# Keys and values in broadcast products, a reordered dispatch border, and a last batch in halves

**Trace summary.** The page is one execution under the profiler, slowest core; times in us unless marked ns, Lnnn a source line. Parts: engine busy times, 40 slices in busy tenths (PEclk is TensorE's granted clock), DMA queues, the critical chain, the costliest instruction groups (busy, mean ns, idle before and its releaser), DMA issues. The chain is left out here.

```text
span 296.1 us, 6937 instructions
## 1 busy us (share of the span) xinstructions
PE 279.1 (94%) x2131; PEld 241.8 (82%) x2131; DVE 240.2 (81%) x631; ACT 164.9 (56%) x398; POOL 169.8 (57%) x234
## 2 busy tenths in 40 slices
PE   8899999999999999999999889999999778999992
PEld 7668999999999999999998778887546557888881
DVE  3788999999999999999998566776685796899961
ACT  3355454555545656555555557766265553767664
POOL 3256888888988889888898420000100024777783
PEclk9999999999999999999999999999999689999998
DMA  6695053354433544424442107621000000233231
GB/s 194 128 327 202 3 155 81 122 162 143 141 93 118 143 155 128 120 95 139 142 130 69 35 20 224 197 78 52 4 0 2 0 2 20 87 93 89 92 106 56
DMA packets 19886, 30.70 MB, mean 104 GB/s; under 512 B 2579, under 2 KB 16278, under 8 KB 19862
## 3 DMA queue, kind: packets, MB, share of 16 engines
q1 hardware_dynamic: 19142, 29.55, 32.9%
q10 hardware_dynamic: 720, 0.85, 0.8%
HBM read 26.19 MB, written 4.20 MB: 103 GB/s over the span
## 5 line engine op out<-in xcount | busy, mean ns | idle before, releaser
L1258 POOL TENSOR_TENSOR shared<-shared,crec 128x512 f32<-128x512 f32 x16 | 16.9, 1058 | 40.4 <-DVE crec L1593 40.4
L1439 DVE TENSOR_TENSOR shared<-psum,A_i 128x384 f32<-128x384 f32 x64 | 32.5, 549 | 2.6 <-PE psum L611 1.9
L1231 POOL TENSOR_TENSOR shared<-shared 128x768 f32<-128x768 f32 x16 | 29.5, 1843 | 6.9 <-DVE shared L1439 6.9
L1225 POOL TENSOR_TENSOR shared<-shared 128x768 f32<-128x768 f32 x16 | 29.5, 1844 | 6.2 <-DVE shared L1390 5.7
L1439 DVE TENSOR_TENSOR shared<-psum,A_r 128x384 f32<-128x384 f32 x64 | 31.2, 549 | 0.3
L1233 POOL TENSOR_TENSOR shared<-shared 128x768 f32<-128x768 f32 x16 | 29.2, 1824 | 0.1
L719 PE MATMUL psum<-dft_i_sb,shared 128*128 128x128 f32 x192 | 25.5, 283 | 1.2 <-POOL shared L1231 0.6
L1043 ACT ACTIVATE shared<-psum,main_sb 128x256 f32<-128x256 f32 x48 | 19.2, 471 | 10.5 <-PE psum L691 10.5
L719 PEld LDWEIGHTS psum<-dft_i_sb,shared 128*128 128x128 f32 x192 | 22.6, 191 | 2.8 <-issue 1.5
L728 PE MATMUL psum<-dft_i_sb,shared 128*128 128x128 f32 x192 | 24.1, 275 | 0.0
L708 PE MATMUL psum<-main_sb,shared 128*128 128x128 f32 x192 | 24.1, 275 | 0.0
(11 more groups left out here) (213 smaller groups left out, 815.6 us busy)
## 6 DMA issues: line engine op xcount, KB each, us to landing
exp_sb<-experts SPq DMA_DIRECT2D x16, 768.0 KB, 4.5
x_sb<-x_scratch SPq DMA_DIRECT2D x24, 128.0 KB, 2.2
x_sb<-x SPq DMA_DIRECT2D x16, 128.0 KB, 2.1
x_scratch<-x_sb SPq DMA_DIRECT2D x16, 128.0 KB, 1.7
out<-shared SPq DMA_DIRECT2D x16, 128.0 KB, 1.7
xT_sb<-xT SPq DMA_DIRECT2D x14, 128.0 KB, 2.2
tokens_in<-x_scratch SPq DMA_DIRECT2D x8, 128.0 KB, 3.0
shared<-bias SPq DMA_DIRECT2D x4, 256.0 KB, 3.6
```

Of the source, the lines that this page charges most:

```text
L1225: tt(g_sb[:, :, :, :].rearrange("p c h n -> p c (h n)"), y_sb[:, :, :, :].rearrange("p c h n -> p c (h n)"), u_sb[:, pb, :, :], ALU.mult). ...
L1231: tt(Y_r[:, :, :], rr[:, :, :], ii[:, :, :], ALU.subtract).then_inc(s_Y, 1)
L1258: tt(cp[:, pb, :, :, :].rearrange("p c h (g s) -> p (c h g) s", s=S), ce[:, pb, :, :], crec[:, pb, :].unsqueeze(2).to_broadcast([P, 2 * H, ...
L1439: last = tt(o[:, q, :], bank[b + q][:, 0:CH], a[:, q, :], ALU.mult)
```

**Old kernel.**

| quantity | value |
|---|---|
| time, median of 3 runs (lowest to highest) | 296.7 us (296.7 to 296.88) |
| the profiled execution: its time, its span | 297.95 us, 296.1 us |
| TensorE busy | 279.1 us (94%) |
| VectorE busy | 240.2 us (81%) |
| ScalarE busy | 164.9 us (56%) |
| GpSimd busy | 169.8 us (57%) |
| mean granted TensorE clock, 230 to 240 us | 0.66 of full speed |

**Reference program.**

```python
def _L0_attn_ref(x, ...):                 # mixer
    u = silu(x @ u_w + u_b)
    v = silu(x @ v_w + v_b)               # 384 channels
    a = coefficients(position) * decay    # a small network of 4 layers
    out = irfft(rfft(a, 2n) * rfft(v, 2n))[:n]
    return (u * out) @ o_w + o_b

def _mha(q, k, v, Wq, bq, Wk, bk, Wv, bv, Wo, bo):   # 16 heads of 8
    scores = einsum('bqhd,bkhd->bhqk', q @ Wq + bq, k @ Wk + bk) / sqrt(8)
    return einsum('bhqk,bkhd->bqhd', softmax(scores), v @ Wv + bv) @ Wo + bo

def _L0_ffn_ref(x, slot_query, ...):
    o = slot_query + _mha(slot_query, x, x, d_...)    # dispatch: 16 slots per sequence
    h = layernorm(o) * e_ln_g + e_ln_b                # one expert per slot
    o = o + (silu(h @ W1 + b1) * silu(h @ Wg + bg)) @ W2 + b2
    return _mha(x, o, o, c_...)                       # combine: tokens look at the slots

x = layernorm(x + _L0_attn_ref(x))
x = layernorm(x + _L0_ffn_ref(x))
```

**Change tried.**

- Keys: the bias enters the keys' accumulator on TensorE by a product of the identity with a broadcast column, and each piece becomes one masked broadcast product on VectorE. The pieces' borders move from (0, 2, 8, 12, 16) to (0, 2, 6, 11, 16).
- Values: ScalarE adds the bias in one instruction, GpSimd spreads them in two products (batches 0 to 3, then 4 to 15).
- Queries: three pairs instead of two before the experts, one after them, and one in each of the first four combine steps.
- Border from the mixer to dispatch: first scores, biases and exponentials come earlier in their engines' orders; two dispatch steps of TensorE come before the last batch's output projection.
- Start: the slot scores (`dA`) move from the first mixer step to ahead of the spectrum products.
- End: the last batch is finished in two halves, each with its own statistics, normalisation (now on VectorE) and store.

```diff
-KEYS = (0, 2, 8, 12, 16)
-EARLY_Q = 2
+KEYS = (0, 2, 6, 11, 16)
+EARLY_B = 4
+EARLY_Q = 3
+TAIL_Q = 4
...
 (TensorE, start)
+            pe.wait_ge(s_dqb, 1)
+            blocks = dq_blocks[:, :, :].rearrange("p h s -> p (h s)")
+            mm(bank[4][:, 0:HS], slot("d_WkT"), blocks, start=True, stop=True)
+            for c in range(2):
+                last = mm(bank[4][:, HS + c:HS + c + 1], blocks[:, c * P:(c + 1) * P], slot("d_bk"),
+                          start=True, stop=True)
+            last.then_inc(s_dA, 1)
 
             pe.wait_ge(s_coef, 1)
             pe.wait_ge(l_t, 16)
+            pe.wait_ge(s_v, 1)
             for part in range(2):
                 for q in range(NQ):
                     if part == 1 and q == 0:
-                        pe.wait_ge(s_dqT, 1)
-                    if part == 1 and q == 1:
-                        pe.wait_ge(s_v, 1)
+                        pe.wait_ge(s_prep, 1)
...
 (TensorE, mixer step)
-                    if isinstance(t, int) and t == 0:
-                        slot_scores()
                 if isinstance(t, int) and t == B:
                     dispatch(0, 0, lambda k: k >= 0)
+                    pe.wait_ge(s_y, 2 * B)
+                    dispatch(0, 1, lambda k: k >= -1)
...
                     pe.wait_ge(s_u, t + 1)
+                    if isinstance(t, int) and t == B - 1:
+                        pe.wait_ge(s_prod, 4 * B)
+                        scores(0, 0)
                     pe.wait_ge(s_Y, 2 * t + 1)
...
                     if isinstance(t, int) and t == B - 1:
-                        pe.wait_ge(s_prod, 4 * B)
-                        scores(0, 0)
+                        scores(0, 1)
...
 (TensorE, experts)
-            for n in range(EARLY_Q):
-                queries(n, query_bank(n))
+            queries(0, query_bank(0))
+            queries(1, query_bank(1))
             for c in range(2):
                 pe.wait_ge(e_xn, c + 1)
-                if c == 1:
-                    pe.wait_ge(c_q, EARLY_Q)
                 nc.tensor.transpose(bank[6 + c][:, 0:P], exn[:, c, :], ident).then_inc(e_pe, 1)
...
+            queries(2, query_bank(2))
+            pe.wait_ge(c_q, 2)
...
             turn(1)
+            mm(bank[6][:, 0:S * B], ident, slot("c_bk").to_broadcast([P, S * B]), start=True, stop=False)
             down(3)
...
 (TensorE, combine)
-                    for n in queries_of(t):
+                    n = t + TAIL_Q
+                    if n < PAIRS:
...
+                if t == B + 1:
+                    turned(t, p)
+                if t == B + 2:
+                    pe.wait_ge(c_y, B - 3)
+                    pe.wait_ge(l_x1[1], 16 * PAIRS)
+                    for h in range(2):
+                        o = bank[last_bank(h)][:, 0:D]
+                        mm(o, ident, x1_in[:, 1, h * D:(h + 1) * D], start=True, stop=False)
+                        mm(o, ones_bf[:, :], row_parts[:, ROW_C:ROW_C + D], start=False, stop=False)
+                    pe.wait_ge(c_pT, B)
+                    pe.wait_ge(c_vo, B)
+                    for h in range(2):
+                        for c in range(2):
+                            final = mm(bank[last_bank(h)][:, 0:D], cPT[:, 1, c, h * P:(h + 1) * P], vo[:, 1, c, :],
+                                       start=False, stop=(c == 1))
+                        final.then_inc(c_ops, 1)
+                elif has(-3):
...
 (ScalarE)
+                if isinstance(t, int) and t == B:
+                    weights(0, 0)
                 if has(-1):
...
+                if isinstance(t, int) and t == B:
+                    dispatch(0, 0, lambda k: True)
                 if has(-2):
                     normalise(*later(j, p, -2))
...
-            for h in range(HT):
-                last = nc.scalar.activation(vb[:, :, h, :], bank[5][:, 0:S * B].rearrange("p (s b) -> p b s", b=B),
-                                            ACT.Identity, bias=bvm[:, h:h + 1], scale=const("tilemask")[:, h:h + 1])
-            last.then_inc(c_v, 1)
+            nc.scalar.activation(cvT[:, :, :], bank[5][:, 0:S * B].rearrange("p (s b) -> p b s", b=B), ACT.Identity,
+                                 bias=slot("c_bv")).then_inc(c_v, 1)
...
 (GpSimd)
+            pool.wait_ge(c_v, 1)
+            for b0, b1 in ((0, EARLY_B), (EARLY_B, B)):
+                tt(vb[:, b0:b1, :, :], cvT[:, b0:b1, :].unsqueeze(2).to_broadcast([P, b1 - b0, HT, S]),
+                   const("tilemask").unsqueeze(1).unsqueeze(3).to_broadcast([P, b1 - b0, HT, S]),
+                   ALU.mult).then_inc(c_vb, 1)
...
 (VectorE)
                 if isinstance(t, int) and t == B:
                     bias(0, 0)
+                    bias(0, 1)
                 if has(-1):
                     unfold(t)
...
-                for h in range(HT):
-                    last = ts(kb[:, b0:b1, h, :], heads, slot("c_bk"), const("tilemask")[:, h:h + 1], ALU.add, ALU.mult)
-                last.then_inc(c_kb, 1)
+                tt(kb[:, b0:b1, :, :], heads.unsqueeze(2).to_broadcast([P, b1 - b0, HT, S]),
+                   const("tilemask").unsqueeze(1).unsqueeze(3).to_broadcast([P, b1 - b0, HT, S]),
+                   ALU.mult).then_inc(c_kb, 1)
...
+                if t == B + 2:
+                    dve.wait_ge(c_mv, B - 1)
+                    dve.wait_ge(c_nb, B - 2)
+                    for h in range(2):
+                        dve.wait_ge(c_ops, B + h)
+                        nc.vector.bn_stats(st_sb[:, h, :], bank[last_bank(h)][:, 0:D]).then_inc(c_bn, 1)
...
+                    for h in range(2):
+                        dve.wait_ge(c_rstd, B + h)
+                        ts(y_out[:, 1, h, :], bank[last_bank(h)][:, 0:D], cmv[:, 1, h, 0:1], crstd[:, 1, h:h + 1],
+                           ALU.subtract, ALU.mult).then_inc(c_last, 1)
+                    return
```

More of the change, by code:

```diff
@@ L83, in out_bank, with last_bank @@
     return 5 + t % 3
-def queries_of(t):
-    return {0: (3,), 1: (4, 5), 2: (6,), 3: (7,)}.get(t, ())
 def query_bank(n):
-    return {0: 3, 1: 7, 2: 7, 3: 5, 4: 7, 5: 5, 6: 7, 7: 6}[n]
+    return {0: 3, 1: 2, 2: 1}.get(n, 5 if n % 2 == 0 else 7)
+def last_bank(h):
+    return (5, 2)[h]
 def later(j, p, k):
@@ L251, in build @@
         dqT = sb("dqT", [P, S])
-        dq_blocks = g_sb.rearrange("p c h n -> p (c h n)")[:, 2 * P:2 * P + HS].rearrange("p (h s) -> p h s", h=H)
+        dq_blocks = ir.rearrange("p q c -> p (q c)")[:, 0:HS].rearrange("p (h s) -> p h s", h=H)
         dA = sb("dA", [P, HS])
@@ L296, in build @@
         ones_f = sb("ones_f", [P, P])
-        bvm = sb("bvm", [P, HT])
+        cvT = A_i.rearrange("p q c -> p (q c)")[:, 0:B * S].rearrange("p (b s) -> p b s", s=S)
         kb, vb = (exp_sb.rearrange("p h f -> p (h f)")[:, k * B * HT * S:(k + 1) * B * HT * S].rearrange(
@@ L371, in build @@
         c_kb, c_vb, c_nb, c_nmean = sem("c_kb"), sem("c_vb"), sem("c_nb"), sem("c_nmean")
-        c_v = sem("c_v")
+        c_v, c_last = sem("c_v"), sem("c_last")
         c_qps, c_q, c_vops, c_vo = sem("c_qps"), sem("c_q"), sem("c_vops"), sem("c_vo")
@@ L475, in between @@
                     tokens(2)
+                    tokens(3)
             steps(sp, step, 4, 2, 0, B + 2, between)
-            tokens(3)
             for p in range(2):
@@ L490, in residuals @@
                 t = 2 * j + p
-                if has(-4):
+                if isinstance(t, int) and t == B + 3:
+                    for h in range(2):
+                        sp.wait_ge(c_last, h + 1)
+                        sp.dma_start(out[B - 1, :, h * D:(h + 1) * D], y_out[:, 1, h, :]).then_inc(st_out[1], 16)
+                elif has(-4):
                     sp.wait_ge(c_y, t - 3)
@@ L500, in _ @@
             for p in range(2):
-                sp.wait_ge(st_out[p], 16 * PAIRS)
+                sp.wait_ge(st_out[p], 16 * (PAIRS + p))
         @block.tensor
@@ L658, in step @@
                         pe.wait_ge(s_prod, 4 * t)
-                    if isinstance(t, int) and t == 1:
-                        pe.wait_ge(s_prep, 1)
                     pe.wait_ge(s_dhi, t + 1)
@@ L741, in step @@
                     final.then_inc(s_xtps, 1)
[L744 to L751, removed]
+            steps(pe, step, 4, 2, 0, B + 1)
             for t in range(2, B + 1):
-                if t == 3:
+                if t == 4:
                     step((B + 1) // 2, (B + 1) % 2, lambda k: k == -2)
@@ L830, in down @@
                 wait(pe, e_yc, g - 1)
+                if g == 1:
+                    pe.wait_ge(c_q, EARLY_Q)
                 if g == 0:
@@ L855, in keys_of @@
                 pe.wait_ge(e_o2, 2 * k + 2)
-                mm(bank[6][:, k * 2 * EG * B:(k + 1) * 2 * EG * B], slot("c_Wk"), pair(k), start=(k == 0),
+                mm(bank[6][:, k * 2 * EG * B:(k + 1) * 2 * EG * B], slot("c_Wk"), pair(k), start=False,
                    stop=(k == 1)).then_inc(e_pe, 1)
@@ L883, in _, with turned @@
             values_of(1)
+            pe.wait_ge(e_ugT, GROUPS)
```

(153 more changed lines are left out.)

4 lines of the change are left out of this document (removed).

**Predicted.** VectorE was taken as the bound at the start of combine, TensorE's waits for ScalarE at the border. Gains 5.5, 2.5 and 0.4 less losses 0.8 and 0.7 sum to 6.9 us, rounded down: 290.0 us, between 286.8 and 293.5.

**After the run.** Faster: a run takes 2.5% less time than it did.

The changed kernel takes 289.62 us (median of 9 runs, lowest 289.14) beside 296.79 us for the kernel before on the same chip: ratio 0.9753, 95% interval 0.9739 to 0.9768, which is 7.3 us (6.9 to 7.7) of 296.7. Executions that took over 1.5% longer than the fastest of their kernel are left out of the ratios, and of the medians given for the experiments. The profiled executions differ by more, 287.4 us of span against 296.1. That execution of the kernel before is a long one: its mean granted TensorE clock was 0.984, while other executions of it, at 0.994 to 0.997, had spans of 294.3 to 295.3 us. So what follows reads places and mechanisms from the traces and sizes from the times.

A forecast was written before the change was run, and what follows sets the result against it.

The forecast's parts named there:

- Combine gains 5.5 us: Start of the combine stage: fewer VectorE key products let the first maximum and the next five batches come earlier; gain 5.5 us.
- the steps ahead of it among the experts lose 0.7: Ahead of the experts: an added query pair and the key bias product on TensorE lose about 0.7 us.
- VectorE is the bound: Start of combine: VectorE's eight key products a piece set the pace, 1.84 us for the first two batches before the scores.
- The first row maximum comes 1.4 us earlier: Start of combine: with one key product a piece, about 0.4 us for the first, the first maximum comes 1.4 us earlier.
- five batches take 17 us instead of 21.1: Combine, first to sixth row maximum: later key pieces shrink from 2 to about 0.7 us and sit in the scores' wait.
- One product in place of eight: Keys at the start of combine: one VectorE product a piece, about 0.4 us for the first instead of 1.84.
- The border gains 2.5 us: Mixer to dispatch: earlier scores and biases and a later last projection remove TensorE's 1.28 and 1.21 us waits; gain 2.5 us.
- The start loses 0.8 us: Kernel start: slot scores moved ahead of the spectrum products, where nothing hides them, lose about 0.8 us.
- The last batch in halves gains 0.4 us: Kernel end: halving the last batch gains perhaps 0.4 us.
- The way to slower: Combine start: GpSimd's values could take 7.4 us, delaying first weights and scores; about 298 us, chance of slower 0.03.

**Why the prediction was right, and where its reasons were not whole.**

The main cause of the measured 7.3 us is the start of the combine stage. With keys, values and the places of the query products put back together, and all else as changed, the kernel took 294.94 us, 0.9943 of the kernel before, where the changed kernel is at 0.9753: 5.6 us of the 7.3, give or take 0.8, with what these changes cost among the experts taken off. The border from the mixer to dispatch is the second: with it alone put back the kernel was at 0.9826, a cost of 2.2 us, give or take 1.2.

The trace of the kernel before shows what held TensorE at the start of combine: the waits of three products (L784 are query pairs, L922 begins the second output; the bracket gives the idle time and what ended it), and three microseconds in which the clock was at 0.50 (stretch, length, busy time and instructions of TensorE, its weight loads, VectorE, ScalarE and GpSimd, granted clock, DMA share and GB/s):

```profile
232.06 2.08 PE L784 MATMUL psum<-x1T_all,slot_sb 128*128 128x256 f32 x4 [1.41 <-ACT exp_sb L1125]
...
243.70 1.13 PE L784 MATMUL psum<-x1T_all,slot_sb 128*128 128x256 f32 x4 [1.47 <-DVE exp_sb L1565]
...
248.76 0.70 PE L922 MATMUL psum<-x_sb,const_sb 128*128 128x256 f32 x2 [1.19 <-ACT x1T_all L1098]
...
232.00:235.00 3.00, 2.94 (x12) 2.11 (x12) 2.42 (x9) 1.79 (x4) 0.00 (x0) 0.50 0.00 0
```

- *Combine gains 5.5 us, the steps ahead of it among the experts lose 0.7.* Together 4.8 were forecast and 5.6 measured. The size was nearly right; the reason was not whole, and that the sum came out so close is in part luck. The forecast named one bound, VectorE's eight key products a piece. With the keys alone put back the kernel lost 2.4 us, give or take 1.2, and not 5.5. With the values alone put back on ScalarE it lost 2.7, give or take 1.9: TensorE then waits 2.33 us for ScalarE, does 0.67 us of work in 3, and is granted 1.2 GHz instead of 2.4 right after, so that a query pair takes 1.98 us instead of 1.13. With the query places alone put back it lost 1.5, give or take 0.7. Keys and values together cost 3.2: while VectorE makes the first keys, ScalarE already spreads values, and TensorE's wait for them is 1.41 us and not 2.33. The step that failed is "VectorE is the bound" as the reason for the whole gain. The keys were one of three holds of similar cost, and the change took all three away. The rows above had the others: the wait of 1.41 us for ScalarE's values with the clock at 0.50 behind it, and the waits of 1.47 us for the last key piece and 1.19 us for ScalarE's copy, which the last query pair's place brought. The forecast left them out of its sum.
- *Among the experts 0.7 us are lost.* In the traces the stretch from the last transposes of dispatch to the first key product grew by 1.0 us, from 25.3 (202.73 to 228.04) to 26.3 (200.56 to 226.85). No run undid this part alone.
- *The first row maximum comes 1.4 us earlier, five batches take 17 us instead of 21.1.* From the first key product to the first maximum it took 0.9 us less in the trace (1.77 instead of 2.68), and the five batches took 14.5. The first key piece did shrink from 1.84 to 0.42 us, as estimated, but TensorE was then still busy with a query pair and began the scores at 227.84, 0.6 us after the keys were done. The 14.5 was better than forecast because the 17 took off the later key pieces only; the wait for the values, the clock behind it and the query pair's waits went too.
- *One product in place of eight.* With the keys put back, VectorE's products over 32 columns took 0.23 us each (1.84 / 8) and those over 64 columns 0.26 (2.10 / 8): twice the columns, 14% more time, so most of the cost goes with the number of instructions, about 0.2 us each by an estimate from these two figures. The Trainium skill, "VectorE: DVE Perf Modes", section "The TRN2 errata — SBUF-src ops pay a fixed extra latency per instruction", gives a VectorE instruction from PSUM to SBUF, as these are, a fixed 120 cycles beside the part that grows with its elements, which is 0.125 us at its 0.96 GHz by an estimate; the trace agrees that there is a fixed part, and shows a larger one.
- *The border gains 2.5 us.* Measured 2.2, by the mechanism forecast: with it put back, TensorE's waits of 1.28 and 1.22 us for ScalarE's exponentials were there again.
- *The start loses 0.8 us.* The slot scores and the short products behind them took 0.80 us there (14.90 to 15.70), as forecast, but the first transform began only 0.49 us later (20.64 against 20.15), mainly because TensorE came to that place 0.4 us earlier than the kernel before had come there (14.56 against 14.95 for the product ahead); the cause of that stays open. The place they left filled with a wait of 1.34 us for ScalarE, as forecast. No run undid this part.
- *The last batch in halves gains 0.4 us.* Nothing: 14.88 us from the sixteenth row maximum to the end, 14.89 before. The trace shows the batch before the last behind the last one's transposes, and the last one's first half waiting 0.79 us for that batch's chain on GpSimd. That this wait is what ate the gain is read from the trace and was not tried.
- *The way to slower, values on GpSimd taking 7.4 us and holding up the scores.* They took 3.82 us, done at 231.45, and the first weights were wanted at 233.10, so nothing waited. A price per element from one 256-element product of 0.92 us was twice too high.

**What to carry to other kernels.**

At the start of a stage look at every engine's waits, not only at the engine with the longest row: several can hold the same stretch at different steps, and each hold has its own price. Prices do not simply add. One hold can run while another lasts, as the values did behind the keys, and part of what is gained at one bound can be lost at the next, as 1.1 us of the keys' gain was. A wait of TensorE has a second price where the granted clock falls behind it and TensorE is then the bound, as with ScalarE's values; with the keys alone put back the clock fell as well, to 0.61 from 234 to 237 us, in a stretch where VectorE was busy throughout and set the pace. An operation taken out of a place where its engine would have waited leaves the wait there. And cutting a last piece in halves gained nothing here, where the piece before it was moved behind its first products.

**What the runs showed of the hardware that was not expected.**

The granted clock differs between executions of one and the same kernel: with the values put back on ScalarE, one execution had a mean granted clock of 0.998 and a span of 289.3 us, three had 0.991 to 0.992 and spans of 290.5 to 292.8. The profiled one, 290.5 us, has the stretch told above, where after 0.67 us of TensorE work in 3 the engine ran at 0.50 for the next 3. The clock is not all of the spread: 290.7 and 292.8 us came at the same mean of 0.991. The Trainium skill, "TensorE: Matmul & The Clock Gate", section "What's actually happening", says that the clock is set by how busy the engine has been, at one of two levels; this trace agrees, with 0.99 in the stretch of the wait and 0.50 in the next. What decides in which executions it falls was not shown.

GpSimd's masked broadcast product took 3.82 us for 2,048 elements a partition (1.87 ns each). Its 256-element product took 0.92 us in the kernel before (3.6 ns each) and 0.72 in the changed kernel (2.8 ns each).
